# Attention pooling: the last eight second-layer units of four chunks gathered in one PSUM tile, b3 moved into the mask penalty, two PSUM banks for widened weights

**Profile.** The page is one execution under the profiler, slowest core; times in us unless marked ns, Lnnn a source line. Parts: engine busy times, 40 slices in busy tenths (PEclk is TensorE's granted clock), DMA queues, the critical chain, the costliest instruction groups (busy, mean ns, idle before and its releaser), DMA issues.

```text
span 198.9 us, 9331 instructions; the slowest of 8 cores (193.4 to 198.9 us)
## 1 busy us (share of the span) xinstructions
PE 163.5 (82%) x3880; PEld 123.3 (62%) x3880; DVE 117.8 (59%) x612; ACT 123.0 (62%) x344; POOL 98.2 (49%) x130
## 2 busy tenths in 40 slices
PE   0669677558996899989849999499999999999393
PEld 0447457536675688969739668377776779787131
DVE  4350256263424256695526856096669696969996
ACT  2059578163697387787646778078778787876100
POOL 1947548060587266666636667247666666400000
PEclk9999999996999699999999999889999999999955
DMA  5999999999727002618440358107100000000000
GB/s 132 258 324 325 343 330 323 338 335 348 285 80 252 6 3 57 279 22 307 157 186 3 119 217 301 37 0 263 78 3 3 3 5 5 3 3 3 2 28 2
DMA packets 3497, 28.68 MB, mean 144 GB/s; under 512 B 512, under 2 KB 640, under 8 KB 1408
## 3 DMA queue, kind: packets, MB, share of 16 engines
q1 hardware_dynamic: 3456, 28.09, 42.2%
HBM read 27.96 MB, written 0.13 MB: 141 GB/s over the span
## 4 chain that ended last, share of the span: by engine, by line
PE 64%; DVE 19%; issue 11%; ACT 2%; DMA 2%; ACTq 0%; DVEq 0%
PE bank L404 30%; PE bank L422 20%; PE bank L455 8%; DVE xs L369 7%; PE bank L438 6%; DVE part L352 3%; DVE rest L354 3%; DMA early_sb<-in_early 2%; DVE masked L344 1%; DVE part L357 1%; DVE parts L362 1%; DVE wx L315 1%; ACT e L300 1%; ACT t L291 1%; DVE e_recip L350 1%
## 5 line engine op out<-in xcount | busy, mean ns | idle before, releaser
L291 ACT ACTIVATE t<-bank,bias 128x200 f32<-128x200 f32 x256 | 88.8, 429 | 30.6 <-PE bank L404 21.2
L369 DVE SCALAR_TENSOR_TENSOR xs<-xs,bank 128x200 f32<-128x200 f32 x256 | 79.3, 358 | 40.1 <-PE bank L455 39.9
L404 PE MATMUL bank<-xs,wx 128*32 128x200 f32 (+1 forms) x1536 | 89.5, 348 | 13.7 <-DVE wx L315 6.9
L262 POOL TENSOR_TENSOR wx<-wx_raw,w_xbc 128x320 f32<-128x320 f32 x63 | 54.9, 872 | 69.8 <-PE bank L404 69.3
L422 PE MATMUL bank<-t,w_all 128*9 128x200 f32 (+1 forms) x1024 | 64.1, 342 | 10.7 <-issue 10.7
L404 PEld LDWEIGHTS bank<-xs,wx 128*32 128x32 f32 (+1 forms) x1536 | 55.8, 109 | 27.3 <-issue 16.1
L455 PE MATMUL bank<-parts,user_sel 128*32 128x200 bf16 x1024 | 56.6, 264 | 7.8 <-DVE xs L369 3.2
L455 PEld LDWEIGHTS bank<-parts,user_sel 128*32 128x32 bf16 x1024 | 34.4, 99 | 24.1 <-issue 10.7
L252 POOL TENSOR_TENSOR wx_raw<-early_sb 128x320 f32<-128x320 f32 x63 | 45.7, 725 | 3.8 <-DMA early_sb<-in_early 3.8
L422 PEld LDWEIGHTS bank<-t,w_all 128*9 128x9 f32 (+1 forms) x1024 | 35.2, 103 | 17.8 <-issue 12.5
L279 ACT ACTIVATE t<-bank 128x400 f32<-128x400 f32 x64 | 32.7, 511 | 11.7 <-PE bank L422 11.3
(11 more groups left out here) (25 smaller groups left out, 15.2 us busy)
## 6 DMA issues: line engine op xcount, KB each, us to landing
xs<-in_xT SPq DMA_DIRECT2D x15, 1600.0 KB, 11.9
xs<-in_xT SPq DMA_DIRECT2D x4, 400.0 KB, 8.1
valid_i<-in_masks SPq DMA_DIRECT2D x1, 1100.0 KB, 18.0
later_sb<-in_later SPq DMA_DIRECT2D x1, 316.5 KB, 6.6
early_sb<-in_early SPq DMA_DIRECT2D x1, 288.0 KB, 3.4
out<-pooled_sb SPq DMA_DIRECT2D x1, 120.0 KB, 1.7
out<-pooled_sb SPq DMA_DIRECT2D x1, 8.0 KB, 1.4
```

Source lines behind the costliest of these rows:

```text
L262: nc.gpsimd.tensor_tensor(wx[:, i % WBUF, :, :], wx_raw[:, i % 2, :, :], w_xbc[:, :].rearrange("p (a h) -> p a h", a=1).broadcast_to([128, ...
L291: last = nc.scalar.activation(t1[:, i % 2, j, :], z1_ps[n][:, m * L:(m + 1) * L], ACT.Tanh, bias=bias1[:, j, i:i + 1], scale=0.5)
L369: nc.vector.scalar_tensor_tensor(x_of(u), x_of(u), 1.0, wide_ps[q % WIDE][:, m * L:(m + 1) * L], ALU.mult, ALU.mult, accum_out=pooled_sb[: ...
L404: last = nc.tensor.matmul(z1_ps[n][at:at + units, m * L:(m + 1) * L], wx[:, i % WBUF, j, h:h + units], x_of(i * CHUNK + j), start=True, st ...
```

**Starting point.**

| | us |
|---|---|
| median of 3 runs | 200.62 |
| lowest, highest | 199.49, 202.27 |
| the profiled execution's own time | 200.94 |
| its span, slowest core | 198.9 |
| spans of the 8 cores | 193.4 to 198.9 |
| TensorE matmul busy | 163.5 |
| TensorE weight load busy | 123.3 |
| VectorE busy | 117.8 |
| ScalarE busy | 123.0 |
| GpSimd busy | 98.2 |
| first layer's tanh of 200 columns (L291), mean of one | 0.429 |
| second layer's tanh of 400 columns (L279), mean of one | 0.511 |

**Computes.**

```python
# queries (2048, 128), user_behaviors (2048, 200, 128), masks (2048, 200) of 0/1, all else fp32
# w1 (512, 80), b1 (80), w2 (80, 40), b2 (40), w3 (40, 1), b3 (1)
q = broadcast_to(queries[:, None, :], (B, L, 128))
feats = concatenate([q, x, q - x, q * x], axis=-1)          # x = user_behaviors
h = sigmoid(einsum('blf,fh->blh', feats, w1) + b1)
h = sigmoid(einsum('blh,hk->blk', h, w2) + b2)
scores = einsum('blk,ko->blo', h, w3) + b3
scores = where(masks != 0, scores, -2.0 ** 32 + 1.0)
attn = softmax(scores, axis=1)
return sum(attn * x, axis=1)
```

**Change tried.**

- The units 32 to 39 of four successive chunks (a batch) go into one tile of a bank of their own: for chunk c of the batch, weights of 32 columns, of which only columns 8c to 8c+7 are not zero, are accumulated on the sums of the chunks before it. One tanh of 200 columns takes them all, once a batch.
- The units 0 to 31 of two successive chunks share a bank, and one tanh of 400 columns takes both.
- The score matmuls read the gathered tile four times, each time with weights that pick the eight rows of one chunk.
- b3 and the constant share of the second layer no longer come through a constant unit; they are added to the mask penalty, in a second pass over the penalty table.
- The gathered tile takes a bank, and the widened weights have two in place of three.
- The preparation on VectorE has sixteen small operations and a fill for the placed weights.

```diff
@@ -18,7 +18,7 @@
 BLOCKS = USERS // BLOCK
 XBUF = 8
 WBUF = 4
-WIDE = 3
+WIDE = 2
 
 
 SIZES = (4, 4, 8, 8, 8, 8, 8, 4, 4, 4, 4)
@@ -34,21 +34,21 @@
 
 
 PIECES = ((0, 32), (32, 32), (64, 16))
+
+
 REST = H2 - TILE
-W2_COLS = H2 + 1
 ONE_BIAS = 20.0
-ONE_WEIGHT = 1000.0
 PENALTY = 2.0 ** 96
 
 Q_COLS = USERS
 EARLY_COLS = Q_COLS + 4 * H1
 
 C_PICK = 0
-C_USER = C_PICK + 2 * 2 * TILE
+C_USER = C_PICK + 2 * (1 + BATCH) * TILE
 C_OFF = C_USER + BLOCK * 2
 C_B1 = C_OFF + PARTS - 1
 C_W2 = C_B1 + CHUNK
-C_ONES = C_W2 + CHUNK * W2_COLS
+C_ONES = C_W2 + CHUNK * H2
 C_W2B2 = C_ONES + 128
 C_SPOT = C_W2B2 + H2
 C_SHIFT = C_SPOT + CHUNK
@@ -124,7 +124,7 @@
         q_all = early_sb[:, 0:Q_COLS]
         w1_sb = early_sb[:, Q_COLS:EARLY_COLS].rearrange("p (c h) -> p c h", h=H1)
         later_sb = sb("later_sb", [128, C_END])
-        pick = later_sb[:, C_PICK:C_USER].rearrange("p (h m c) -> p h m c", h=2, m=2)
+        pick = later_sb[:, C_PICK:C_USER].rearrange("p (h m c) -> p h m c", h=2, m=1 + BATCH)
         user_rows = later_sb[:, C_USER:C_OFF]
         taken_off = [later_sb[:, C_OFF + n:C_OFF + n + 1] for n in range(PARTS - 1)]
         b1_cols = [later_sb[:, C_B1 + j:C_B1 + j + 1] for j in range(CHUNK)]
@@ -140,18 +140,21 @@
         w_xbc = sb("w_xbc", [128, H1])
         bias1 = sb("bias1", [128, CHUNK, CHUNKS])
         table_warm = sb("table_warm", [128, 1])
-        w2_all = sb("w2_all", [128, CHUNK, W2_COLS])
-        w3_shifted = sb("w3_shifted", [128, 1])
-        w3_pick = sb("w3_pick", [128, 2, 2, TILE])
+        w2_main = sb("w2_main", [128, CHUNK, TILE])
+        w2_rest = sb("w2_rest", [128, CHUNK, BATCH, TILE])
+        shift = sb("shift", [128, 1])
+        w3_pick = sb("w3_pick", [128, 2, 1 + BATCH, TILE])
         user_sel = sb("user_sel", [128, GROUP_MAX * CHUNK, TILE], bf16)
         valid_i = sb("valid_i", [128, GROUPS, L], int32)
+        invalid = sb("invalid", [128, GROUPS, L])
         penalty = sb("penalty", [128, GROUPS, L])
 
         xs = sb("xs", [128, XBUF, BLOCK, L])
         wx = sb("wx", [128, WBUF, CHUNK, H1])
         wx_raw = sb("wx_raw", [128, 2, CHUNK, H1])
         t1 = sb("t1", [128, 2, CHUNK, L])
-        t2 = sb("t2", [128, 2, BATCH, 2 * L])
+        t2 = sb("t2", [128, 2, BATCH, L])
+        t2_rest = sb("t2_rest", [128, 2, L])
         masked = sb("masked", [128, L])
         top = sb("top", [128, 1])
         e = sb("e", [128, L])
@@ -164,7 +167,8 @@
         pooled_sb = sb("pooled_sb", [128, USERS])
 
         bank = [ctx.enter_context(nc.psum_tensor(f"bank{i}", [128, 512], fp32)) for i in range(8)]
-        z1_ps, z2_ps, wide_ps, score_ps = bank[0:2], bank[2:4], bank[4:7], bank[7]
+        z1_ps, z2_ps, wide_ps = bank[0:2], bank[2:4], bank[4:6]
+        score_ps, rest_ps = bank[6][:, 0:L], bank[7][:, 0:L]
 
         in_early, in_later, in_mask = sem("in_early"), sem("in_later"), sem("in_mask")
         x_first = [sem(f"x_first{c}") for c in range(BLOCK // CHUNK)]
...
@@ -271,13 +279,18 @@
 
             def second_tanh(k):
 
-                g = k // BATCH
-                act.wait_ge(z2_mm, k + 1)
-                if k % BATCH == 0 and g >= 2:
-
-                    act.wait_ge(score_mm, g - 1)
-                nc.scalar.activation(t2[:, g % 2, k % BATCH, :], z2_ps[k % 2][:, 0:2 * L], ACT.Tanh,
-                                     scale=0.25).then_inc(t2_done, 1)
+                b, c = divmod(k, BATCH)
+                if c % PAIR == PAIR - 1:
+                    p = k // PAIR
+                    act.wait_ge(z2_mm, p + 1)
+                    if c == PAIR - 1 and b >= 2:
+
+                        act.wait_ge(score_mm, b - 1)
+                    nc.scalar.activation(t2[:, b % 2, c - 1:c + 1, :].rearrange("p c l -> p (c l)"),
+                                         z2_ps[p % 2][:, 0:PAIR * L], ACT.Tanh, scale=0.25).then_inc(t2_done, 1)
+                if c == BATCH - 1:
+                    act.wait_ge(rest_mm, k + 1)
+                    nc.scalar.activation(t2_rest[:, b % 2, :], rest_ps, ACT.Tanh, scale=0.25).then_inc(t2_rest_done, 1)
 
             for i in range(STEPS):
                 if i < CHUNKS:
@@ -285,7 +298,7 @@
                         act.wait_ge(z1_mm, 2 * i + n + 1)
                         if n == 0 and i >= 2:
 
-                            act.wait_ge(z2_mm, i - 1)
+                            act.wait_ge(rest_mm, i - 1)
                         for m in range(PAIR):
                             j = PAIR * n + m
                             last = nc.scalar.activation(t1[:, i % 2, j, :], z1_ps[n][:, m * L:(m + 1) * L],
@@ -304,6 +317,7 @@
 
         @block.vector
         def _(dve):
+            nc.vector.memset(w2_rest[:, :, :, :], 0.0).then_inc(w2_rest_zeroed, 1)
             for n in range(2):
                 nc.vector.memset(z1_ps[n][:, 0:PAIR * L], 0.0).then_inc(zeroed, 1)
             for n in range(2):
@@ -322,17 +336,24 @@
                                         ALU.add, ALU.mult).then_inc(bias1_set, 1)
             dve.wait_ge(const_mm, 1)
             for j in range(CHUNK):
-                nc.vector.scalar_tensor_tensor(w2_all[:, j, :], z2_ps[1][:, 0:W2_COLS], spots[j], w2_rows[:, j, :],
+                nc.vector.scalar_tensor_tensor(w2_main[:, j, :], z2_ps[1][:, 0:TILE], spots[j], w2_rows[:, j, 0:TILE],
                                                ALU.mult, ALU.add).then_inc(w2_set, 1)
-            nc.vector.tensor_tensor(w3_shifted[:, :], z2_ps[1][:, 2 * TILE:2 * TILE + 1], w3_rest, ALU.add).then_inc(w3_shift_set, 1)
-            dve.wait_ge(w3_shift_set, 1)
+            dve.wait_ge(w2_rest_zeroed, 1)
+            for j in range(CHUNK):
+                for c in range(BATCH):
+                    nc.vector.scalar_tensor_tensor(w2_rest[:, j, c, c * REST:(c + 1) * REST], z2_ps[1][:, TILE:H2], spots[j],
+                                                   w2_rows[:, j, TILE:H2], ALU.mult, ALU.add).then_inc(w2_set, 1)
+            nc.vector.tensor_copy(shift[:, :], z2_ps[1][:, 2 * TILE:2 * TILE + 1]).then_inc(shift_set, 1)
             nc.vector.tensor_scalar(w3_pick[:, :, 0, :], pick[:, :, 0, :], w3_main, None, ALU.mult).then_inc(w3_set, 1)
-            nc.vector.tensor_scalar(w3_pick[:, :, 1, :], pick[:, :, 1, :], w3_shifted[:, :], None, ALU.mult).then_inc(w3_set, 1)
+            nc.vector.tensor_scalar(w3_pick[:, :, 1:1 + BATCH, :], pick[:, :, 1:1 + BATCH, :], w3_rest, None, ALU.mult).then_inc(w3_set, 1)
             nc.vector.tensor_copy(user_sel[:, :, :],
                                   user_rows.rearrange("p (u a) -> p u a", a=1).broadcast_to([128, GROUP_MAX * CHUNK, TILE])
                                   ).then_inc(user_sel_set, 1)
             dve.wait_ge(in_mask, 16)
-            nc.vector.tensor_scalar(penalty[:, :, :], valid_i[:, :, :], 0, PENALTY, ALU.is_equal, ALU.mult).then_inc(penalty_set, 1)
+            nc.vector.tensor_scalar(invalid[:, :, :], valid_i[:, :, :], 0, PENALTY, ALU.is_equal, ALU.mult).then_inc(invalid_set, 1)
+            dve.wait_ge(shift_set, 1)
+            dve.wait_ge(invalid_set, 1)
+            nc.vector.tensor_scalar(penalty[:, :, :], invalid[:, :, :], shift[:, :], None, ALU.add).then_inc(penalty_set, 1)
             dve.wait_ge(penalty_set, 1)
 
             def find_top(g):
@@ -341,7 +362,7 @@
                 if g >= 1:
 
                     dve.wait_ge(e_done, g)
-                nc.vector.tensor_tensor_reduce(masked[:, :], score_ps[:, 0:L], penalty[:, g, :], 1.0, 3.0e38,
+                nc.vector.tensor_tensor_reduce(masked[:, :], score_ps, penalty[:, g, :], 1.0, 3.0e38,
                                                ALU.add, ALU.min, top[:, :]).then_inc(top_done, 1)
 
             def split_weights(g):
@@ -408,24 +429,32 @@
 
             def second_layer(k):
 
+                b, c = divmod(k, BATCH)
+                p, n = divmod(k, PAIR)
                 pe.wait_ge(t1_done, 2 * (k + 1))
                 if k == 0:
                     pe.wait_ge(bias1_set, CHUNK)
-                    pe.wait_ge(w2_set, CHUNK)
-                if k == 1:
-                    pe.wait_ge(w3_shift_set, 1)
-                if k >= 2:
-
-                    pe.wait_ge(t2_done, k - 1)
-                for m, cols in enumerate((TILE, REST + 1)):
-                    for j in range(CHUNK):
-                        last = nc.tensor.matmul(z2_ps[k % 2][TILE * j:TILE * j + cols, m * L:(m + 1) * L],
-                                                w2_all[:, j, m * TILE:m * TILE + cols], t1[:, k % 2, j, :], start=True, stop=True)
-                last.then_inc(z2_mm, 1)
+                    pe.wait_ge(shift_set, 1)
+                    pe.wait_ge(w2_set, CHUNK * (1 + BATCH))
+                if n == 0 and p >= 2:
+
+                    pe.wait_ge(t2_done, p - 1)
+                for j in range(CHUNK):
+                    last = nc.tensor.matmul(z2_ps[p % 2][TILE * j:TILE * (j + 1), n * L:(n + 1) * L], w2_main[:, j, :],
+                                            t1[:, k % 2, j, :], start=True, stop=True)
```

(46 more changed lines are left out.)

**Predicted.** TensorE was taken to bound the kernel from about 40 us on. The terms gave 200.6 - 0.5 + 3 + 0.2 = 203.3 us, likeliest 202.3 us as TensorE's pauses take some stalls; range 199.5 to 205.5 us.

**Outcome.** Slower: a run takes 3.9% more time than it did.

| | before | after |
|---|---|---|
| median, us | 201.59 (5 runs) | 209.77 (5 runs) |
| lowest, highest, us | 199.49, 203.54 | 207.37, 210.65 |
| span of the slowest core, us | 198.9 | 207.3 |
| TensorE matmul busy, us | 163.5 | 160.9 |
| VectorE busy, us | 117.8 | 127.5 |

The changed kernel takes 1.0389 times the time of the kernel before, 95% interval 1.0322 to 1.0456: slower by 8 us, where 202.3 us was forecast with a range up to 205.5 us. The ratio is not that of the two medians, as it leaves out the executions in the chip's slower state, two of the five after. In the later comparisons, with more runs, the kernel before had a median of 200.8 to 200.9 us.

The account below looks back on a forecast made before the run.

Parts of the forecast that it names:

- the drain: Last stretch of widening and pooling: taken as bound by VectorE, so the lost third bank adds nothing there.
- the boundaries between softmaxes: TensorE's third widened pair waits until the first is pooled: +0.5 us at perhaps six of ten later boundaries, +3 us.
- pauses of TensorE would hide some of the stalls: Over the whole span: TensorE's pauses take some stalls, so 202.3 us is likeliest in place of the sum's 203.3 us.
- TensorE's work does not change: Second layer and scores: eight matmuls each stay eight, and 32 columns cost the same as 9, at a 342 ns mean.
- ScalarE's saving is off the path: Tanh of the second layer: 32.7 us busy become about 23.2 us, 9.5 us less, but only 0.5 us given back.
- long splits beside GpSimd: Softmax boundaries, in the slow case only: long splits beside GpSimd pay 0.9 us each.
- strongest way to slower: Ten boundaries each pay 0.5 us, long splits 0.9 us, the drain starves once: 207 us; slower by over 2% 0.20.
- the longer preparation and the second pass over the penalty: At the start: VectorE's sixteen extra operations fit behind the first chunk; the second penalty pass, 1.3 us, costs +0.2 us.

**Why the prediction was wrong.**

The measured outcome is 3.9% slower, with medians of 201.6 and 209.8 us; the prediction had 202.3 us and a range up to 205.5 us. The main cause is the third PSUM bank for widened weights, given up for the gathered tile. The kernel before with two banks and nothing else changed took 206.2 us against 200.8 us (ratio 1.0287), and the changed kernel with three banks again took 201.2 us (ratio 1.0013). The rest, about 1%, is a meeting of GpSimd and VectorE that the leaner ScalarE brings about.

The prediction's sum failed in two terms that it put at nothing. The drain, the last stretch in which only widening and pooling remain, cost 1.6 to 1.8 us. The meeting cost 1.8 to 3.1 us. A third term, 3 us for the boundaries between softmaxes, was somewhat small: the bank alone cost 5.4 us, and without the drain's 1.8 us about 3.6 us are left for them (an estimate). The prediction also took 1 us off because pauses of TensorE would hide some of the stalls; no run isolates that.

- **Right: TensorE's work does not change.** The prediction said that the 32-column matmuls cost as much as the 9-column ones. They take 337 ns; the mean of both forms was 342 ns before.
- **Right: ScalarE's saving is off the path.** It was put at 9.5 us, worth 0.5 us. ScalarE's busy time fell from 123.0 to 112.2 us, and the kernel with the new second layer and three banks was no faster than the one before; once the meeting was gone too, it was 0.5% faster (199.9 us). What was missed is that a faster engine off the path moves others; see the last point but one.
- **Right in kind, too small: the missing bank at the boundary of two softmaxes.** This step put the loss at 0.5 us at six of ten boundaries, read from the end of the parts and of the first pair's pooling. With the bank as the only change, TensorE widens the third pair 4.56 us after the maximum, before 3.89 us: 0.67 us. The part of it that was left out is the hand-over, 0.14 us from the end of a pooling (155.62 us in the timeline after) to the matmul that it releases (155.76 us). The count held: with two banks alone, waits for VectorE of over 0.5 us stand at six or seven of the first ten boundaries of each core, at none before.
- **Wrong: the drain.** The prediction counted it as bound by VectorE and so as free. From the last maximum to the end of the span it took 14.9 us before, 16.6 us with two banks alone and 16.5 us after: 1.6 us more on the slowest core, 1.8 us by the medians of the eight cores. VectorE pools a pair in 0.57 us, and with two banks TensorE starts the pair after next only when the earlier one is pooled. Sixteen widening matmuls, two pairs, come every 1.37 us, 0.69 us a pair (starts in the timeline after, drain):

```profile
196.86 1.09 PE L486 MATMUL bank<-parts,user_sel 128*32 128x200 bf16 x16 [0.28 <-DVE xs L390]
198.23 1.09 PE L486 MATMUL bank<-parts,user_sel 128*32 128x200 bf16 x16 [0.28 <-DVE xs L390]
199.60 1.09 PE L486 MATMUL bank<-parts,user_sel 128*32 128x200 bf16 x16 [0.28 <-DVE xs L390]
```

 Before, with three banks, 104 such matmuls, 13 pairs, ran in one stretch without a wait, 0.56 us a pair:

```profile
188.66 7.33 PE L455 MATMUL bank<-parts,user_sel 128*32 128x200 bf16 x104 [0.21 <-DVE xs L369]
```

 In this stretch TensorE runs at half its clock in every kernel: the granted clock falls from 1.00 to 0.50 (2.4 to 1.2 GHz) at 188.7 us before and at 195.4 us after, and stays there. TensorE had been busy for 1.2 of the 4 us from 184 us before, and for 0.2 of the 2 us from 192 us after. The pages' rows of the granted clock, in 40 slices of the span, before and then after:

```profile
PEclk9999999996999699999999999889999999999955
```

```profile
PEclk9999999999698899999999999999999999999855
```

 By the traces' own times this is most of what makes two banks too few here. After the change, at half clock, VectorE starts on a pair 0.57 us after TensorE (196.86 to 197.43 us) and TensorE is released 0.80 us later (198.23 us): 1.37 us for two pairs. At full clock, at the drain's start, the same two steps take 0.40 and 0.79 us:

```profile
193.49 0.35 DVE L390 SCALAR_TENSOR_TENSOR xs<-xs,bank 128x200 f32<-128x200 f32 x1
...
194.28 0.35 PE L486 MATMUL bank<-parts,user_sel 128*32 128x200 bf16 x8 [2.07 <-DVE xs L390]
...
194.68 0.36 DVE L390 SCALAR_TENSOR_TENSOR xs<-xs,bank 128x200 f32<-128x200 f32 x1
...
197.43 0.36 DVE L390 SCALAR_TENSOR_TENSOR xs<-xs,bank 128x200 f32<-128x200 f32 x1 [0.15 <-PE bank L486]
```

 The estimate from them is 1.19 us for two pairs, 0.60 us a pair, close to VectorE's 0.57 us: at full clock the step would nearly have held. No run kept the clock up in the drain, so this share is worked out and not shown by a run.

- **Missed: GpSimd meets the split.** In the step of a split ScalarE had a tanh of 400 columns (0.48 us) between the exponential and the next chunk's tanh; the change takes it away there. The next first layer starts 0.4 us earlier, and so does GpSimd's add, now just ahead of VectorE's last split operation, which takes 0.93 us in place of 0.37 us at 34 of 88 boundaries. With that tanh put back as an operation on scratch, none of 88 took 0.9 us or more and the changed kernel took 206.7 us in place of 209.8 us; with three banks the same scratch tanh brought 201.2 to 199.9 us. Between the ratios the gain is 0.9% and 0.7%; both pairs of intervals overlap, the second only at its ends, so the size is not settled. The intervals between maxima show the gain too: the three whole intervals of four chunks near the end, from one maximum to the next, have a mean of 10.74 us over the eight cores after the change and 10.37 us with the scratch tanh; with three banks, 10.05 and 9.60 us. The prediction had "long splits beside GpSimd" in its strongest way to slower, at 0.9 us a boundary, but not that the change itself would lengthen them.
- **Not the cause: the longer preparation and the second pass over the penalty.** The prediction gave them 0.2 us, with the second pass at 1.3 us; it took 1.79 us. The first maximum starts 1.4 us later in the median of the cores (25.1 against 23.7 us), the third at 61.5 us in both. The kernel with three banks has this preparation and is level with the kernel before. They were not taken out one by one.

The boundary term and the drain add up in the last stretch, which has a split every four chunks. The time from one maximum to the next, at one place of one core each, is 9.67 us before (157.80 to 167.47), 10.39 us with two banks alone (169.14 to 179.53), 10.97 us after (161.60 to 172.57), 10.40 us after with the scratch tanh (158.38 to 168.78). So here a boundary costs 0.7 us for the bank and, where the meeting occurs, 0.6 us for it, not 0.5 us. Over the eight cores the mean of three such intervals is 9.63 us before and 10.32 us with two banks alone. At a boundary two banks are dear because the split is long: with GpSimd stopped, which ends the split 2.8 us after the maximum in place of up to 4.4 us, that mean is 9.36 us in the changed kernel and 9.19 us in the kernel before, 0.17 us apart (first-layer weights of later chunks stale in both). The changed kernel then took 202.1 us, 7.7 us less, the kernel before 198.0 us, 2.9 us less; the 4.1 us between them are more than the drain's 1.8 us, and what the rest is stays open.

The Trainium skill (PSUM — Partial Sum Buffer, Specifications) counts 8 banks of 2 KiB, 512 fp32 values, for a partition. All eight are named in the kernel, so each bank that a change takes is another stage's buffer. That a bank was better taken from the second layer's pair than from the widened weights is shown by the 201.2 us against 209.8 us.

What stays open: TensorE pauses several times for up to 3.2 us with no releaser in the profile, in sum 17.7 us before and 15.8 us after. They were not studied, and they blur what a boundary is worth over the whole span.

**What to carry to other kernels.**

Before a ring of buffers between two engines is cut, take the longest stretch in which the consumer does something else, and compare it with the work that the producer has until it needs the buffer again; then look at the stretch in which only these two run, where a ring of two exposes the producer's time and the hand-over (here 0.69 us a pair against 0.57 us), and look at the granted clock there: a price read at full clock can be too low. If a buffer must go, try each ring in turn: one stage can lose it for nothing where another pays 3%. When work is taken from an engine off the path, ask which operations now start earlier, and whether one of them shares a port with the engine on the path; an earlier GpSimd operation can cost more than the saved one was worth.

**What was not expected of the hardware.**

- A VectorE operation of 128x200 with two SBUF inputs took 0.37 us alone and 0.93 us behind a GpSimd add that had started 0.15 us before it; when VectorE was first (151.52 us, the add at 151.76 us), it kept its 0.37 us. Four tenths of a microsecond in the order decide.
- The whole split took 2.8 us from the maximum to the parts without GpSimd, and up to 3.85 us before and 4.4 us after with it, by which of its operations met one of GpSimd's. The first operation of the split, 0.38 us alone, took 1.09 us beside an add.
- Work added to ScalarE, 16 tanh of about 0.53 us, made the kernel with three banks faster by 0.7%.
- In the drain TensorE was granted 0.50 of its clock in every kernel. With three banks 13 pairs still ran at VectorE's 0.56 us a pair; with two banks a pair took 0.69 us.
